# A delta-rule recurrence in a two-layer decoder: next token's sum by a scan, squares on ScalarE, pair products read back from DRAM

## The chip, the cores and the metric

The kernel runs on all 8 cores of one Trainium2 chip. The metric is the device time in microseconds of the slowest core, the median of several executions. Engines are named as in the profile: PE (TensorE), DVE (VectorE), ACT (ScalarE), POOL (GpSimd), SP (the queue that issues most DMAs).

## The reference, cut to what matters

The model is a decoder of two layers on x (16, 128, 128). Each layer is attention, then a second block that uses a context, then a feed-forward part, each followed by a layer norm. The change lies wholly in the second block of the first layer, a recurrence over the 128 tokens:

```python
lr = 1.0 / X.shape[-1]                      # 1/128
def step(W, x_t):                           # W (b, o, i): 16 matrices of 128 x 128
    pre = jnp.einsum('boi,bi->bo', W, x_t)
    y_t = jax.nn.sigmoid(pre)
    dW = jnp.einsum('bo,bi->boi', y_t, x_t) - (y_t ** 2)[..., None] * W
    return (W + lr * dW, y_t)
_, m_traj = lax.scan(step, W_init, jnp.swapaxes(X, 0, 1))
```

W is never formed. With a_t = 1 - lr y_t^2, the sum for a later token t, p_t = W x_t, obeys p_t <- a_s p_t + y_s lr (x_s . x_t) for each step s before it. Only dot products of tokens ("grams", lr x_s . x_t) are needed.

## The kernel before, in words

All 8 cores compute the whole first-layer attention and the whole recurrence for all 16 batches; from the second norm on each core has its own 2 batches. The recurrence keeps output channels on the 128 partitions and, in the free dimension, token by batch (`XTt`, `YT`).

The 128 tokens are cut into NBLK = 16 blocks of C = 8 tokens. An engine's program is `blocks(...)`: `slot(k, j)` for k = 0..15 with j = k % 2, written out by hand; only semaphores order the engines against each other.

**Ahead of the blocks** an inner `nc.Block()` transposes x, computes W0 x (`W0X`), the grams of every pair of tokens of a batch (`GF`, kept by DVE in L689 for the far products) and clears buffers. Where it ends, all engines meet (the branch at L581) before the main `nc.Block()` begins.

**Inside a block** a step s = 0..7 goes round between DVE and ACT. ACT makes y = sigmoid(pm[s]) (L883) and copies it into `YT` (L885). DVE computes sq = -lr y^2 (L934), gt = pair gram times y for the n = 7-s later tokens (L936), qt = (1+sq) pm for the next token and then for the rest (L941), adds both for the next token (L949), rescales the coefficients `CF` (L941, 16 (s+1) elements) and adds for the rest (L958). All of it in SBUF. The pair grams of a block, `GB`, come from POOL (`products`, 7 multiplications of x with itself per block, L565), one PE matmul with a constant matrix (`broadcast`, L791) and an ACT copy (`keep_gb`, L870).

**Between two blocks** lies a chain: the last `CF` on DVE -> PE transpose (L812) -> ACT copy `cTk` (L879) -> PE matmul `np` (L816) -> DVE add into `pm` (L925, L926) -> sigmoid. Beside it DVE multiplies `rp`, the far part, by the decay (`t0`, L916), takes a reciprocal (L921), POOL makes `U` (L768), PE transposes it (L824), ACT keeps it as `uTk` (L890, queued between the sigmoids of s = 0 and s = 1), and SP sends it into `UT` (L779, 12 times).

**Near and far grams.** In even slots PE computes the grams with the blocks that follow (`grams`, L796, from the contiguous copy `xblk` that POOL makes in `stationary`, L575); ACT copies them out (L895) and POOL masks them (`gm`, L750 and L754). In odd slots from k = 3 to 13 PE computes the far part for the next two blocks: W0 x (L801, L802), 16 matmuls with `GF` and `UT` (L856) and one with `uTk` (L860), which ends in `rp_ready`; `t0` of the next block waits for that. At the end of an even slot PE runs 40 dummy matmuls (`keep_clock`, L132).

Of the kernel before, what the change touches and what calls it, by code (L numbers as in the profile page):

```python
# [53 lines left out]
def decoder_program(nc, a, out):  # L54
    with ExitStack() as ctx:
# [469 lines left out]

        def recurrence(XTt, YT, more_loads):
            s_ = lambda what: sem(f"rec_{what}")
            w0x_ready, w0x_kept, padded = s_("w0x_ready"), s_("w0x_kept"), s_("padded")
# [8 lines left out]
            ut_landed = [s_(f"ut_landed{i}") for i in range(2)]
            CB = C * B
            FAR = NBLK - 4
            NG = B * C * (C - 1) // 2  # L540
            first = [sum(B * (C - 1 - r) for r in range(s)) for s in range(C)]
            with ExitStack() as scope:
# [15 lines left out]
                def products(k, j):
                    if k >= NBLK:
                        return  # L560

                    need(nc.gpsimd, gb_ready, k - 1)
                    for s in range(C - 1):
                        n = C - 1 - s
                        ins = nc.gpsimd.tensor_tensor(  # L565
                            prod[:, j, first[s]:first[s] + B * n].rearrange("p (t b) -> p t b", b=B),
                            XTt[:, bass.ds(C * k + s, 1), :].to_broadcast([P, n, B]),
                            XTt[:, bass.ds(C * k + s + 1, n), :], ALU.mult)
                    ins.then_inc(prod_ready, 1)


                def stationary(k, j):
                    if k >= NBLK:
                        return
# [164 lines left out]
                def _(pool):  # L739
# [4 lines left out]
                    def slot(k, j):  # L744
# [993 lines left out]
```

## Time and profile before

| | us |
|---|---|
| median of 3 runs | 565.6 (565.48 to 566.03) |
| profiled execution, span of the slowest core (6) | 564.5 |
| other cores' spans | 558.6 to 563.3 |
| main Block of the recurrence, first to last step | 252.9 to about 418 |
| DVE busy over the whole span | 425.9 (75%) |
| ACT / POOL / PE busy | 365.3 / 175.5 / 480.9 |

The span runs from a core's first to its last instruction; about 1.1 us of the median lies outside it. Every row below is of core 6. A row of the timeline gives start, length, engine, line, operation, output and inputs, and in brackets idle time before it and what ended it. "xN" means N merged instructions.

### The profile page before, as it was taken

The numbers are of one execution on the slowest core, as the hardware profiler recorded it, in microseconds if no ns is written. First come the engines' busy times: TensorE is split into PE (matmuls) and PEld (weight loads), VectorE is DVE, ScalarE is ACT, GpSimd is POOL, SyncE is SP. The second block draws the span as 40 slices with busy tenths as digits, with TensorE's granted clock in tenths as the row PEclk, the third lists the DMA queues.
The fourth block names the chain that finished last, engine by engine and source line by source line (L and its number), as shares of the span: only waits on it lengthen the run. The fifth ranks groups of instructions, "written<-read, shape, count | busy, mean of one in ns | idle before, by whom it ended". The sixth has DMA issues, their size and how long they took to land. (4 is left out here: it accounts for less than half of the span.)

```text
span 564.5 us, 9720 instructions; the slowest of 8 cores (558.6 to 564.5 us)
## 1 busy us (share of the span) xinstructions
PE 480.9 (85%) x2471; PEld 369.0 (65%) x2471; DVE 425.9 (75%) x2092; ACT 365.3 (65%) x1247; POOL 175.5 (31%) x284
## 2 busy tenths in 40 slices
PE   6999999999999999874577978878759189898995
PEld 3787888888888887662366766557534147465894
DVE  1699888999899998468888878878877865263764
ACT  1699999999999999434444444444434539282762
POOL 0135334333444234156234234233103760000000
PEclk8899999999999999987667657567689579687999
DMA  8770000000000000060000000000000000000000
GB/s 165 210 227 1 1 1 2 1 2 0 2 0 2 1 1 1 21 228 1 10 5 7 10 6 5 12 5 6 0 2 0 1 0 2 0 2 1 1 1 10
DMA packets 6718, 13.45 MB, mean 24 GB/s; under 512 B 2148, under 2 KB 4904, under 8 KB 5896
## 3 DMA queue, kind: packets, MB, share of 16 engines
q1 hardware_dynamic: 6584, 12.32, 7.7%
q10 hardware_dynamic: 80, 0.52, 0.4%
q8 instruction: 20, 0.33, 0.2%
q14 instruction: 34, 0.28, 0.2%
HBM read 11.93 MB, written 0.13 MB: 21 GB/s over the span
## 5 line engine op out<-in xcount | busy, mean ns | idle before, releaser
L234 POOL TENSOR_TENSOR a_P<-a_P,a_rl 128x512 f32<-128x512 f32 x64 | 66.7, 1042 | 123.1 <-DVE a_rl L478 123.1
L387 ACT ACTIVATE a_P<-a_E,a_least 128x128 f32<-128x128 f32 x256 | 99.9, 396 | 0.0
L883 ACT ACTIVATE rec_CF<-rec_pm 128x16 f32<-128x16 f32 x128 | 27.7, 216 | 67.6 <-DVE rec_pm L949 49.4
L485 DVE CUSTOM_DVE_ANT_0 a_E<-a_sp,causal 128x128 f32<-128x128 f32 x256 | 58.0, 283 | 0.4 <-PE a_sp L139 0.4
L437 DVE TENSOR_TENSOR a_ZL<-a_zp,a_ZH 128x512 fp32r<-128x512 f32 x57 | 39.5, 692 | 17.4 <-ACT a_ZH L373 15.5
L387 ACT ACTIVATION_READ_ACCUMULATOR a_P<-a_E,a_least 128x1 f32 x256 | 49.1, 192 | 0.0
L504 DVE TENSOR_TENSOR a_PTL<-a_tp,a_PTH 128x512 fp32r<-128x512 f32 x64 | 43.6, 682 | 3.2 <-ACT a_PTH L413 3.0
L516 DVE TENSOR_TENSOR a_OL<-a_op,a_OH 128x512 fp32r<-128x512 f32 x64 | 43.6, 681 | 1.0 <-ACT a_OH L419 1.0
L419 ACT CAST a_OH<-a_op 128x512 fp32r<-128x512 f32 x64 | 37.8, 590 | 6.0 <-PE a_op L139 3.1
L322 PE MATMUL a_tp<-ident,a_P 128*128 128x128 f32 x256 | 38.5, 272 | 0.7 <-POOL a_P L234 0.7
L856 PEld LDWEIGHTS rec_rp<-rec_GF,rec_UT 128*128 128x128 f32 x192 | 38.9, 310 | 0.0
L856 PE MATMUL rec_rp<-rec_GF,rec_UT 128*128 128x16 f32 x192 | 38.3, 349 | 0.0
L413 ACT CAST a_PTH<-a_tp 128x512 fp32r<-128x512 f32 x64 | 37.8, 591 | 0.3 <-PE a_tp L322 0.3
L322 PEld LDWEIGHTS a_tp<-ident,a_P 128*128 128x128 f32 x256 | 31.7, 141 | 9.3 <-POOL a_P L234 1.5
L934 DVE SCALAR_TENSOR_TENSOR rec_sq<-rec_CF 128x16 f32<-128x16 f32 x128 | 30.2, 236 | 9.7 <-ACT rec_CF L883 6.3
L565 POOL TENSOR_TENSOR rec_prod<-XTt 128x112 f32<-128x112 f32 (+6 forms) x112 | 35.1, 350 | 2.1 <-ACT XTt L674 2.1
L941 DVE SCALAR_TENSOR_TENSOR rec_qt<-rec_sq,rec_pm 128x16 f32<-128x16 f32 (+5 forms) x208 | 34.6, 203 | 0.0
L1047 POOL TENSOR_TENSOR rstd<-rstd,half 128x4 f32<-128x4 f32 (+1 forms) x8 | 7.1, 890 | 88.1 <-DVE rstd L1503 67.0
L373 ACT CAST a_ZH<-a_zp 128x512 fp32r<-128x512 f32 x57 | 33.4, 586 | 1.2 <-PE a_zp L139 1.2
L812 PE MATMUL rec_ctp<-ident,rec_CF 128*128 128x128 f32 x15 | 6.3, 418 | 30.0 <-DVE rec_CF L941 30.0
L137 PE MATMUL a_op<-a_PTH,a_XSH 128*128 128x512 f32 x64 | 30.8, 481 | 0.3 <-DVE a_PTL L504 0.2
L941 DVE SCALAR_TENSOR_TENSOR rec_CF<-rec_sq,rec_CF 128x16 f32<-128x16 f32 (+7 forms) x128 | 29.6, 231 | 0.8 <-ACT YT L885 0.3
(322 smaller groups left out, 1372.5 us busy)
## 6 DMA issues: line engine op xcount, KB each, us to landing
DWT<-in_dwT SPq DMA_DIRECT2D x1, 1664.0 KB, 8.8
GP<-in_gpT SPq DMA_DIRECT2D x1, 1664.0 KB, 10.0
UP<-in_upT SPq DMA_DIRECT2D x1, 1664.0 KB, 13.5
CTXT<-in_ctxT SPq DMA_DIRECT2D x1, 1024.0 KB, 6.9
XT<-in_xT SPq DMA_DIRECT2D x1, 768.0 KB, 11.4
rec_UT<-rec_uTk SPq DMA_DIRECT2D x12, 64.0 KB
CTXT<-in_wk ACTq DMA_DIRECT2D x1, 512.0 KB, 6.5
RES<-in_wq SPq DMA_DIRECT2D x1, 512.0 KB, 9.5
```

The lines of the kernel that those rows point to most:

```text
L234: nc.gpsimd.tensor_tensor(Pb[:, n % 3], Pb[:, n % 3], rl[:, n % 2, :].unsqueeze(2).to_broadcast([P, HU, S]), ALU.mult).then_inc(pn_ready, 1)
L322: ins = nc.tensor.transpose(tp[n % 2][:, h, :], Pb[:, n % 3, h, :], ident[:])
L387: ins = nc.scalar.activation(Pb[:, n % 3, h, :], Eb[:, n % 2, h, :], ACT.Exp, scale=-1.0, bias=least[:, n % 2, h:h + 1], accum_out=total[: ...
L413: nc.scalar.copy(PTH[:, n % 2], tp[n % 2][:]).then_inc(pth_ready, 1)
L419: nc.scalar.copy(OH[:, n // 4 % 2, :, n % 4, :], op[n % 2][:]).then_inc(oh_ready, 1)
L437: nc.vector.tensor_tensor(ZL[:, m // 4 % 2, m % 4], z_bank(m)[:], ZH[:, m // 4 % 2, m % 4].bitcast(F32), ALU.subtract).then_inc(zl_ready, 1)
L485: ins = nc.vector.tensor_tensor_reduce(Eb[:, n % 2, h, :], sp[n % 2][:, h, :], nmask[:], 1.0, MOST, ALU.add, ALU.min, accum_out=least[:, n ...
L504: nc.vector.tensor_tensor(PTL[:, n % 2], tp[n % 2][:], PTH[:, n % 2].bitcast(F32), ALU.subtract).then_inc(ptl_ready, 1)
L516: nc.vector.tensor_tensor(OL[:, n // 4 % 2, :, n % 4, :], op[n % 2][:], OH[:, n // 4 % 2, :, n % 4, :].bitcast(F32), ALU.subtract).then_in ...
L565: ins = nc.gpsimd.tensor_tensor(prod[:, j, first[s]:first[s] + B * n].rearrange("p (t b) -> p t b", b=B), XTt[:, bass.ds(C * k + s, 1), :] ...
L856: ins = nc.tensor.matmul(rp[:, b, :], UT[:, b, :], GF[:, b, bass.ds(C * k + C, 2 * C)], start=False, stop=False, skip_group_check=True)
L941: decay = lambda to, src, m: nc.vector.scalar_tensor_tensor(to, sq[:, s % 2].unsqueeze(1).to_broadcast([P, m, B]), 1.0, src, ALU.add, ALU. ...
```

## The change

- **The step.** Four values stand side by side per batch. `YC` holds (0, -lr, y, y): ACT's sigmoid writes y twice (32 elements), and `coefs` and `fresh` are its last two columns. `W`, now in PSUM (one buffer per parity), holds for every token row (p, 0, gram with the token before, p). One `tensor_tensor_scan` of 64 elements over (multiply by YC, add W) leaves (1 - lr y^2) p + y g in every fourth element of `PN`, the next sigmoid's input. For the remaining n = 6-s tokens DVE still multiplies grams by y, decays the rows in place in PSUM, and adds both with every sum written twice (`both`, 32 n elements).
- **Squares** move from DVE to ACT (activation Square of y). The copy of y into `YT` moves from ACT (8 per block) to POOL (one per block, behind `U`).
- **Pair grams.** Block 0 still has products, a matmul and a copy. For blocks 1 to 15, SP stores the 8 x 16 x 8 diagonal block of `GF` (8 partitions) to DRAM, 15 DMAs in the inner Block behind `far_gram_kept`; in the main Block SP reads each back broadcast to all 128 partitions (4 KB each, 512 KB in all) into a ring of 3 (`GW`). ACT copies the band of neighbours into `W` (`keep_next`, 112 elements, behind s = 3) instead of `keep_gb` (448, behind s = 4).
- `products`, `stationary` (POOL) and `broadcast` (PE) are gone from the slots. Two memsets of `YC` are added on POOL in the inner Block, and two of `W` on DVE at the start of the main one.

The diff, cut to its core:

```diff
@@ ahead of the blocks
-                xblk = lsb("xblk", [P, 2, CB])
-                prod = lsb("prod", [P, 2, NG])
+                YC = lsb("YC", [P, 2, 1 + C, B, 4])
+                prod = lsb("prod", [P, NG])
+                GW = lsb("GW", [P, GRING, C, B, C])
+                coefs = lambda j, rows: YC[:, j, rows, :, 3]
+                fresh = lambda j, rows: YC[:, j, rows, :, 2]
...
@@ inner Block, sync
                         sp.wait_ge(c_loaded, 16)
+                        sp.wait_ge(far_gram_kept, quads)
+                        for k in range(1, NBLK):
+                            sp.dma_start(gstore[k], GF[C * k:C * k + C, :, C * k:C * k + C]).then_inc(g_stored[k > GFIRST], 16)
@@ main Block, buffers
+                W = [lps(f"W{i}", [P, C, B, 4]) for i in range(2)]
+                twice = lambda ap: ap.unsqueeze(3).to_broadcast(list(ap.shape) + [2])
@@ main Block, gpsimd
-                            stationary(k + 2, 0)
-                            stationary(k + 3, 1)
-                        else:
-                            products(k + 2, 1)
-                            products(k + 3, 0)
...
+                        pool.wait_ge(y_ready, C * k + C)
+                        nc.gpsimd.tensor_copy(YT[:, C * k:C * k + C, :], fresh(j, slice(1, 1 + C))).then_inc(yt_ready, 1)
@@ main Block, sync
+                    def window(k):
+                        sp.wait_ge(g_stored[k > GFIRST], 16 * (GFIRST if k <= GFIRST else NBLK - 1 - GFIRST))
+                        if k > GRING:
+                            sp.wait_ge(gt_ready, (C - 2) * (k - GRING + 1))
+                            sp.wait_ge(next_ready, k - GRING + 1)
+                        sp.dma_start(GW[:, k % GRING].rearrange("p s b t -> p (s b t)"),
+                                     gstore[k].rearrange("s b t -> (s b t)").unsqueeze(0).to_broadcast([P, C * B * C])
+                                     ).then_inc(g_landed[k % GRING], 16)
+                    for k in range(1, GRING + 1):
+                        window(k)
                     for k in range(FAR):
                         sp.wait_ge(ut_kept, k + 1)
                         sp.wait_ge(far_ready, k // 2 + 1)
                         sp.dma_start(UT[C * k:C * k + C, :, :], uTk[:, k % 2, :]).then_inc(ut_landed[k % 2], 16)
+                        if k:
+                            window(k + GRING)
@@ main Block, tensor (slot with j == 0)
-                            broadcast(k + 1, 1)
-                            broadcast(k + 2, 0)
@@ main Block, scalar
-                            nc.scalar.activation(CF[:, j, 1 + s, :], pm[:, s, :], ACT.Sigmoid).then_inc(y_ready, 1)
+                            nc.scalar.activation(YC[:, j, 1 + s, :, 2:4], PN[:, :, 3].unsqueeze(2).to_broadcast([P, B, 2]),
+                                                 ACT.Sigmoid).then_inc(y_ready, 1)
                             act.wait_ge(y_ready, C * k + s + 1)
-                            nc.scalar.copy(YT[:, bass.ds(C * k + s, 1), :], CF[:, j, 1 + s:2 + s, :]).then_inc(yt_ready, 1)
+                            nc.scalar.activation(sq[:, s % 2], YC[:, j, 1 + s, :, 2], ACT.Square, scale=LR ** 0.5).then_inc(sq_ready, 1)
...
-                            if s == 4 and k + 1 < NBLK:
-                                keep_gb(k + 1, 1 - j)
+                            if s == 3 and k + 1 < NBLK:
+                                keep_next(k + 1, 1 - j)
@@ main Block, vector
                         for s in range(C):
...
-                            nc.vector.scalar_tensor_tensor(sq[:, s % 2], y, -LR, y, ALU.mult, ALU.mult).then_inc(sq_ready, 1)
+                            if s < C - 1:
+                                dve.wait_ge(pr_ready, PER * k + min(s, C - 2) + 1)
+                                nc.vector.tensor_tensor_scan(
+                                    PN.rearrange("p b f -> p (b f)"), YC[:, j, 1 + s].rearrange("p b f -> p (b f)"),
+                                    w[:, s + 1].rearrange("p b f -> p (b f)"), 0.0, ALU.mult, ALU.add).then_inc(p_ready, 1)
+                                nc.vector.tensor_tensor(gt[:, s % 2, 0:n], pairs, y.unsqueeze(1).to_broadcast([P, n, B]),
+                                                        ALU.mult).then_inc(gt_ready, 1)
                             dve.wait_ge(sq_ready, C * k + s + 1)
-                                decay(qt[:, s % 2, 0:1], pm[:, s + 1:s + 2, :], 1).then_inc(q_ready, 1)
-                                decay(qt[:, s % 2, 1:n], pm[:, s + 2:C, :], n - 1).then_inc(qr_ready, 1)
-                                nc.vector.tensor_tensor(pm[:, s + 1, :], qt[:, s % 2, 0], gt[:, s % 2, 0], ALU.add).then_inc(p_ready, 1)
+                            if n > 0:
+                                decay(rows(s + 2), rows(s + 2), n).then_inc(q_ready, 1)
...
-                                nc.vector.tensor_tensor(pm[:, s + 2:C, :], qt[:, s % 2, 1:n], gt[:, s % 2, 1:n], ALU.add).then_inc(pr_ready, 1)
+                                nc.vector.tensor_tensor(both(s + 2), twice(rows(s + 2)), twice(gt[:, s % 2, 0:n]),
+                                                        ALU.add).then_inc(pr_ready, 1)
```

## Rows read from the trace of the kernel before

**Rows 1.** The costliest groups: busy, mean ns | idle before, releaser.
```profile
L883 ACT ACTIVATE rec_CF<-rec_pm 128x16 f32<-128x16 f32 x128 | 27.7, 216 | 67.6 <-DVE rec_pm L949 49.4
```
**Rows 2.** Chain of waits, 252 to 418 us: total, times, longest.
```profile
DVE rec_pm L925 <- PE rec_np L816: 18.6, 15, 1.4
```
**Rows 3.** Where line L916 (`t0`) runs: its 15 instructions.
```profile
L916 DVE TENSOR_TENSOR rec_t<-rec_rp,rec_CF x15: 291/292/292, 263.9 to 409.3; 128x128 f32<-128x128 f32 x15
```
**Rows 4.** Timeline of DVE: the end of block 4 and the start of block 5.
```profile
303.70 0.18 DVE L934 SCALAR_TENSOR_TENSOR rec_sq<-rec_CF 128x16 f32<-128x16 f32 x1
303.91 0.26 DVE L941 SCALAR_TENSOR_TENSOR rec_qt<-rec_sq,rec_pm 128x16 f32<-128x16 f32 x2
304.12 0.18 DVE L949 TENSOR_TENSOR rec_pm<-rec_qt,rec_gt 128x16 f32<-128x16 f32 x1
304.21 0.25 DVE L941 SCALAR_TENSOR_TENSOR rec_CF<-rec_sq,rec_CF 128x96 f32<-128x96 f32 x1
304.38 0.17 DVE L958 TENSOR_TENSOR rec_pm<-rec_qt,rec_gt 128x16 f32<-128x16 f32 x1
304.57 0.17 DVE L934 SCALAR_TENSOR_TENSOR rec_sq<-rec_CF 128x16 f32<-128x16 f32 x1
...
305.45 0.18 DVE L934 SCALAR_TENSOR_TENSOR rec_sq<-rec_CF 128x16 f32<-128x16 f32 x1
305.66 0.29 DVE L941 SCALAR_TENSOR_TENSOR rec_CF<-rec_sq,rec_CF 128x128 f32<-128x128 f32 x1
305.98 0.29 DVE L916 TENSOR_TENSOR rec_t<-rec_rp,rec_CF 128x128 f32<-128x128 f32 x1
306.19 0.24 DVE L921 RECIPROCAL rec_RA<-rec_CF 128x16 f32<-128x16 f32 x1
...
308.18 0.18 DVE L934 SCALAR_TENSOR_TENSOR rec_sq<-rec_CF 128x16 f32<-128x16 f32 x1 [0.17 <-ACT rec_CF L883]
```
**Rows 5.** Timeline of ACT in block 4: what stands between s = 0 and s = 1.
```profile
298.35 0.27 ACT L890 COPY rec_uTk<-rec_utp 128x128 f32<-128x128 f32 x1 [0.76 <-PE rec_utp L824]
```
**Rows 6.** Timeline of DVE in block 4: its two longest stretches.
```profile
299.71 0.86 DVE L934 SCALAR_TENSOR_TENSOR rec_sq<-rec_CF 128x16 f32<-128x16 f32 x1
...
301.54 0.82 DVE L941 SCALAR_TENSOR_TENSOR rec_qt<-rec_sq,rec_pm 128x16 f32<-128x16 f32 x2
```
**Rows 7.** Timeline of POOL in blocks 4 and 5.
```profile
299.42 1.12 POOL L750 TENSOR_TENSOR rec_gm<-rec_graw,rec_same 128x384 f32<-128x384 f32 x1 [3.33 <-ACT rec_graw L895]
...
306.93 4.41 POOL L565 TENSOR_TENSOR rec_prod<-XTt 128x112 f32<-128x112 f32 x14
```
**Rows 8.** Timeline of PE in blocks 4 and 5.
```profile
298.96 1.94 PE L791 MATMUL rec_gbp<-rec_prod,rec_lrs 128*128 128x448 f32 x4
...
306.00 0.33 PE L812 MATMUL rec_ctp<-ident,rec_CF 128*128 128x128 f32 x1 [2.45 <-DVE rec_CF L941]
...
307.20 0.56 PE L801 MATMUL rec_rp<-rec_W0XH,rec_identR 128*128 128x256 f32 x1
...
314.56 1.20 PE L860 MATMUL rec_rp<-rec_gm,rec_uTk 128*128 128x256 f32 x2
315.94 0.48 PE L812 MATMUL rec_ctp<-ident,rec_CF 128*128 128x128 f32 x1 [0.18 <-DVE rec_CF L941]
```
**Rows 9.** Windows, blocks 5 and 9: busy (count) per engine, granted clock, DMA.
```profile
306.00:316.00 10.00, 9.37 (x41) 8.49 (x41) 8.30 (x54) 4.21 (x19) 4.82 (x15) 0.52 0.01 2
...
348.00:358.00 10.00, 7.82 (x41) 6.89 (x41) 8.61 (x55) 4.32 (x19) 4.89 (x15) 0.63 0.03 7
```
**Rows 10.** Timeline where the inner Block ends and the main one begins.
```profile
251.86 0.68 DVE L689 TENSOR_SCALAR rec_GF<-rec_fgp 128x512 f32<-128x512 f32 x1
252.83 0.30 POOL L575 COPY rec_xblk<-XTt 128x128 f32<-128x128 f32 x1 [4.47 <-POOLq L581]
```
**Rows 11.** Timeline of SP's issues, 236 to 238 us, and its issues at L779.
```profile
236.44 0.33 SPq L594 DMA_DIRECT2D rec_same<-in_same  x1
236.82 0.43 SPq L596 DMA_DIRECT2D GP<-in_gpT  x1
...
L779 SPq DMA_DIRECT2D rec_UT<-rec_uTk x12: 613/614/776, 266.6 to 382.0; - x12
```

More of the change, by code:

```diff
@@ L41 @@
 LR = 1.0 / D
+GRING = 3
+GFIRST = 2
 EPS = 1e-5
@@ L539, in recurrence @@
             FAR = NBLK - 4
+            NEXT = B * (C - 1)
             NG = B * C * (C - 1) // 2
-            first = [sum(B * (C - 1 - r) for r in range(s)) for s in range(C)]
+            REST = NG - NEXT
+            first = [sum(B * (C - 2 - r) for r in range(s)) for s in range(C - 2)]
+            PER = C - 1
             with ExitStack() as scope:
@@ L552, in recurrence @@
                 UT = lsb("UT", [P, B, D])
-                CF = lsb("CF", [P, 2, 1 + C, B])
-                xblk = lsb("xblk", [P, 2, CB])
-                prod = lsb("prod", [P, 2, NG])
[L558 to L574, printed above, removed]
-                    nc.gpsimd.tensor_copy(xblk[:, j, :], XTt[:, bass.ds(C * k, C), :].rearrange("p t b -> p (t b)")
-                                          ).then_inc(xblk_ready, 1)
+                YC = lsb("YC", [P, 2, 1 + C, B, 4])
[3 more added lines that the diff above has]
+                fresh = lambda j, rows: YC[:, j, rows, :, 2]
                 with ExitStack() as inner:
@@ L614, in _ @@
                         pool.wait_ge(ln_xtt, quads)
-                        products(0, 0)
-                        stationary(0, 0)
+                        nc.gpsimd.tensor_tensor(prod[:, 0:NEXT].rearrange("p (t b) -> p t b", b=B), XTt[:, 0:C - 1, :], XTt[:, 1:C, :], ALU.mult)
+                        for s in range(C - 2):
+                            n = C - 2 - s
+                            ins = nc.gpsimd.tensor_tensor(
+                                prod[:, NEXT + first[s]:NEXT + first[s] + B * n].rearrange("p (t b) -> p t b", b=B),
+                                XTt[:, s:s + 1, :].to_broadcast([P, n, B]), XTt[:, s + 2:C, :], ALU.mult)
+                        ins.then_inc(prod_ready, 1)
                     @block.tensor
@@ L902, in _ @@
                 def _(dve):
+                    for w in W:
+                        ins = nc.vector.memset(w[:, :, :, 1], 0.0)
+                    ins.then_inc(zero_ready, 1)
                     def slot(k, j):
+                        w = W[j]
+                        rows = lambda s: w[:, s:C, :, 3]
+                        both = lambda s: w[:, s:C, :, 0:4:3]
                         if k == 0:
-                            high, low = [w[:, :, 0:C].bitcast(F32).rearrange("p b t -> p t b") for w in W0X]
-                            nc.vector.tensor_tensor(pm[:, 0, :], high[:, 0, :], low[:, 0, :], ALU.add).then_inc(p_ready, 1)
-                            nc.vector.tensor_tensor(pm[:, 1:C, :], high[:, 1:C, :], low[:, 1:C, :], ALU.add).then_inc(pr_ready, 1)
+                            high, low = [v[:, :, 0:C].bitcast(F32).rearrange("p b t -> p t b") for v in W0X]
+                            nc.vector.tensor_tensor(PN[:, :, 3], high[:, 0, :], low[:, 0, :], ALU.add).then_inc(p_ready, 1)
+                            nc.vector.tensor_tensor(both(1), twice(high[:, 1:C, :]), twice(low[:, 1:C, :]), ALU.add).then_inc(pr_ready, 1)
                         else:
@@ L929, in slot @@
+                            nc.vector.tensor_tensor(both(1), twice(np_[:, 1:C, :]), twice(t0[:, 1:C, :]), ALU.add).then_inc(pr_ready, 1)
                         for s in range(C):
[L930 removed]
+                            n = C - 2 - s
+                            y = fresh(j, 1 + s)
+                            square = sq[:, s % 2].unsqueeze(1)
                             dve.wait_ge(y_ready, C * k + s + 1)
[L933 to L934 removed]
```

125 lines of the change are left out of this document (68 added, 57 removed).

## The prediction

> **What bounds the kernel now.** I read the page first, for where DVE and ACT wait for each other, then the chain of waits between 252 and 418 us, then the timelines of a pair of blocks (4 and 5), one engine after the other, and last the place where the main Block begins. The chain that ended last begins only after the recurrence, so it cannot price this change; the recurrence has to be read from its own rows.
>
> The recurrence is serial. ACT is idle for 67.6 us ahead of its 128 sigmoids, 49.4 of them until DVE's add for the next token [rows 1], and DVE is idle 18.6 us in 15 waits for the matmul between blocks [rows 2]. `t0` runs 15 times from 263.9 to 409.3, so a block takes (409.3 - 263.9)/14 = 10.39 us [rows 3]. The transposes at 306.00 and 315.94 give 9.94 us for the odd block 5 [rows 8]; two blocks take 20.8, so an even one takes about 10.8.
>
> Three things make up a block. An undisturbed step takes 0.88 us: 303.70 to 304.57 to 305.45 [rows 4]. The passage between blocks takes 2.73 us, 305.45 to 308.18 [rows 4]. The first step is longer, about 1.3 us, because the sigmoid of s = 1 stands behind the copy of `uTk`, which waited for PE until 298.35 [rows 5]. In even blocks POOL's two mask multiplications come on top: while L750 runs from 299.42 to 300.54 [rows 7], a DVE instruction of 0.18 takes 0.86, and a pair later takes 0.82 instead of 0.26 [rows 6]. I price that at 0.68 + 0.56 = 1.24 us a block.
>
> PE is a second bound, hidden in the odd blocks. In block 5 its far products begin at 307.20 and end at 314.56 + 1.20 = 315.76; the next transpose starts at 315.94 when DVE is done [rows 8]. PE has 0.18 us to spare there. The granted clock of this stretch is 0.52, near the lower of the two levels (1.2 GHz), and PE is busy 9.37 of 10 us. In block 9 the mean is 0.63 and PE is busy 7.82 [rows 9].
>
> **The stores.** The inner Block's last work is the gram copy that ends at 251.86 + 0.68 = 252.54. POOL, idle for 4.47 us, starts together with everyone else at 252.83 [rows 10]: the end of the Block is a meeting of all engines. The change puts 15 DMA issues on SP behind exactly this last copy, so nothing covers them and the meeting waits for SP. An issue costs at least 0.33 us and 0.43 behind another one [rows 11], with 0.05 from the end of one to the next (236.44 + 0.33 to 236.82). The issue of `UT` costs 0.61. That one cuts its transfer into 128 short runs on 8 partitions, which is what a store of an 8 x 16 x 8 block is, so I take 0.61 + 0.04 = 0.65 and 15 x 0.65 = 9.8 us. The bounds are 15 x 0.38 = 5.7 (the cheapest row) and 15 x 0.82 = 12.3 (the dearest of the 12). The transfers themselves run behind the issues.
>
> **The new step on DVE.** A slot of DVE (start to start, no wait between) is 0.09 us for 16 elements and 0.17 for 96 (the rows at 304.12, 304.21 and 304.38, [rows 4]), so 0.074 + 0.001 N. A dependent instruction comes 0.12 after the slot of what it needs: the first of the two decays starts at 303.91, the add that reads it at 304.12, and 0.21 - 0.09 = 0.12. The trace has no scan. It cannot be below 0.14 us for 64 elements. Dearest per element is the reciprocal, 0.24 against 0.17 for 16 elements, 0.0044 more each [rows 4], which would make it 0.42. I take 0.20, near the low end, since multiply and add are cheap but each needs the last result.
>
> The Trainium skill ("DVE: opcode table, instruction layouts, handler registers and perf-mode slots", section 6) says that the built-in scan runs at half throughput; by it the slot would be an estimated 0.074 + 0.128 = 0.20. No row here shows it.
>
> A step has scan, `gt` (16n), decay (16n), coefficients (16(s+1)) and the doubled add (32n), and the next scan needs the finished add: 0.20 + 4 x 0.074 + 0.12 + 0.064 n + 0.016 (s+1) = 0.616 + 0.064 n + 0.016 (s+1), with n = 6-s. That gives 1.02, 0.97, 0.92, 0.87, 0.82, 0.78 for s = 0 to 5. DVE does two instructions fewer a step, but writes more elements and cannot let the doubled add trail. Step 6 has no rows left and goes by the chain: scan 0.20 + 0.12, sigmoid 0.216 + 0.03, together 0.57. Steps 1 to 6 sum to 4.93 against 6 x 0.88 = 5.28, some 0.4 us a block. The square on ACT stands 0.02 behind the sigmoid and lasts about 0.2, ready before DVE has done scan and `gt` (0.20 + 0.17); behind the last token it takes the place of the 0.21 of 305.45 to 305.66 and is worth nothing. Step 0 stays at 1.3 where `uTk` bounds it.
>
> **POOL against DVE.** The masks remain. With the matmuls of L791 gone (1.94 us, [rows 8]), the second mask follows the first at once. Instructions that read sums from PSUM have one SBUF operand; `gt` and the coefficients still have two. In order, `gt` of step 2 meets the first mask (about 0.5 lost) and the coefficients of step 2 the second (0.45): about 1.0 instead of 1.24. The Trainium skill ("SBUF — State Buffer") says that a DVE instruction with two SBUF inputs contends with a GpSimd instruction that reads SBUF, for its whole length. The 0.86 above agrees. The bounds are 0 and 1.24.
>
> **Sum by blocks.**
> - Even blocks 2 to 14: 0.4 + 0.24 = 0.6 each, 7 x 0.6 = -4.2.
> - Odd blocks 3, 5, 7 at the low clock: DVE would need 2.2 + 1.3 + 4.9 + 0.55 = 8.95, but PE needs 9.76 (306.00 to 315.76). The gain is the 0.18 to spare: 3 x 0.2 = -0.6.
> - Odd blocks 9, 11, 13, at a partly high clock: PE is through earlier, DVE bounds, the products (4.41 us of POOL, [rows 7]) no longer disturb it: from 9.9, as in block 5, to 9.0 in two of them, less in block 13, which has half the products: -1.7.
> - Blocks 0 and 1, with products beside both, no far products, and masks in block 0: about -2.2.
> - Block 15: -0.2. The last copy of `YT` on POOL hides behind the last coefficients but for 0.1.
> - Start: two memsets on DVE and two copies on ACT for one: +0.2.
> - Clock: 9.8 us of idle PE ahead of block 0, and a gap behind the dummy matmuls of each even slot that grows from 2.45 [rows 8] by up to 1.94, less the shortening of the block. A transpose is 0.33 at one level and 0.48 at the other [rows 8]; three such PE steps in a passage cost 0.3 to 0.45. I allow 0.9 in all.
>
> -8.9 + 9.8 + 0.2 + 0.9 = +2.0. Against the profiled execution, 564.5 + 2.0 = 566.5 us of span; with the 1.1 outside it, 567.6 against the median of 565.6.
>
> Covered and costing nothing: POOL's memsets of `YC` (it is idle 4.47 us there), `keep_next` (112 elements in a pause of ACT), and the reads into `GW`, three blocks (30 us) ahead except for block 1, whose read is needed some 5 us into block 0. SP's `UT` issues wait only for conditions that hold by then.
>
> **Rivals.**
> - *The issues are cheap* (0.33 + 0.05 each, or POOL's masks hardly meet the new DVE work). For: a transfer of 64 KB was issued in 0.33. Against: the row of `UT`. Then 5.7 in place of 9.8: -2.1, 563.5; with the masks at nothing, 7 us less: about 557. It is faster from where 15 issues cost less than 7.8 us, the recurrence's net gain. Chance 0.31.
> - *The two cancel*, within 1.1 us. Issue of 0.48 to 0.57. Chance 0.17.
> - *The recurrence gives little*: the scan at 0.42 puts 0.22 on six steps of 16 blocks, where DVE bounds (10 blocks' worth, the odd low-clock ones have slack): +13, 580. Against: nothing slow in a multiply and add. Chance 0.05.
> - *PSUM operands are dearer.* Some 18 of DVE's instructions a block touch PSUM. At 0.065 each on 13 blocks it would be +15 us, 583. Reading PSUM costs nothing here: `t0` with `rp` takes 0.29, as the coefficients in SBUF [rows 4]. Writing it by DVE no row shows. Chance 0.04. The Trainium skill ("VectorE: DVE Perf Modes", the TRN2 errata) gives 58 cycles of fixed cost from SBUF and 120 from PSUM; the reads here do not agree.
> - *The read for block 1 is late*: 128 reads of one 4 KB piece. Each us late is one us, once: 568 to 572. Chance 0.06, with what follows.
>
> **The numbers.** My case, slower by 0.2% to 1.3%, has 0.37; it is the likeliest, its own range is 566.7 to 573. A difference below 0.2% (1.1 us) is what a measurement of this kernel can't tell from none. Slower in all 0.37 + 0.05 + 0.04 + 0.06 = 0.52, same 0.17, faster 0.31. The range takes in issues from 0.38 to 0.82 with the masks kept, and half of what their loss could give: 561 to 573.
>
> **What would show it.** 15 issues on SP from 252.6 on and all engines starting near 262; step starts 1.0 falling to 0.8 and 0.57 at the end; odd blocks at 0.5 clock near 9.8 with `t0` waiting for L860's successor; a scan of about 0.29 in length. I am wrong if the issues take under 0.5 us, if an odd block at the low clock is under 9.6, or if even blocks lose nothing to POOL.

## The result and the profile after

The changed kernel takes 576.2 us (575.61 to 576.58, four runs) against 565.5 us for the kernel before on the same chip: 1.0187 times as long, interval 1.0172 to 1.0202. The forecast was 567.6 us, range 561 to 573. The direction was right, the size was not: +10.7 us in place of +2.0.

The page of the changed kernel's profiled execution, its span, and its rows for the sigmoid (L900) and the scan (L965):
```profile
span 574.4 us, 9762 instructions; the slowest of 8 cores (567.6 to 574.4 us)
...
L900 ACT ACTIVATE rec_YC<-rec_PN 128x32 f32<-128x32 f32 x128 | 29.8, 233 | 60.0 <-DVE rec_PN L965 40.9
...
L965 DVE TENSOR_TENSOR_SCAN rec_PN<-rec_YC,rec_W 128x64 f32<-128x64 f32 x112 | 32.2, 287 | 14.1 <-ACT rec_YC L900 3.3
```
ACT is idle for 60.0 us ahead of its sigmoids where [rows 1] has 67.6. That difference is no gain of its own: the square and more copies now stand on ACT. The time between sigmoids is what counts, and for it the slowest cores of the two executions are laid side by side, in five stretches:

| stretch | before | after | difference |
|---|---|---|---|
| start to end of the last gram copy | 252.5 | 253.3 | +0.8 |
| to the start of the main Block | 0.3 | 11.6 | +11.3 |
| to the first sigmoid | 1.5 | 2.3 | +0.8 |
| first to last sigmoid | 163.0 | 161.9 | -1.1 |
| after the last sigmoid | 147.2 | 145.3 | -1.9 |

The sum is +9.9, the difference of the spans (564.5 and 574.4). So the meeting of the engines costs more than all of the loss, and the recurrence gives back next to nothing. (The first and the last stretch hold the same code in both kernels. Over all eight cores their means are 249.9 and 250.5, and 146.7 and 145.6.)

**The meeting.** SP's timeline from the inner Block's end, then the first instructions of DVE and PE in the main one (core 0; start, duration, in brackets the idle time):
```profile
252.64 0.68 DVE L695 TENSOR_SCALAR rec_GF<-rec_fgp 128x512 f32<-128x512 f32 x1
...
253.40 10.63 SPq L596 DMA_DIRECT2D gstore<-rec_GF  x15
...
264.78 1.29 SPq L780 DMA_DIRECT2D rec_GW<-gstore  x3
...
264.90 0.30 DVE L924 MEMSET rec_W<- 128x128 f32 x2 [11.57 <-PEq L576]
...
264.83 1.83 PE L807 MATMUL rec_gp<-rec_prod,rec_lrs 128*128 128x448 f32 x2 [12.54 <-PEq L576]
```
The last copy ends at 253.32. SP issues for 10.63 us, and every engine stands for 11.6 where it stood for 0.3 [rows 10]. DVE's idle time is put down to PE's sequencer, but it ends with SP's row. PE comes out of it at the lower clock: its first pair of matmuls takes 1.83 us, 0.99 in the kernel before, which makes up the +0.8 to the first sigmoid.

**An undisturbed step.** DVE's timeline in block 5, steps 2 to 4 and the passage to block 6:
```profile
321.04 0.33 DVE L993 TENSOR_TENSOR rec_W<-rec_W,rec_gt 128x160 f32<-128x160 f32 x1
321.48 0.29 DVE L965 TENSOR_TENSOR_SCAN rec_PN<-rec_YC,rec_W 128x64 f32<-128x64 f32 x1
321.68 0.25 DVE L977 TENSOR_TENSOR rec_gt<-rec_GW,rec_YC 128x64 f32<-128x64 f32 x1
321.85 0.22 DVE L981 SCALAR_TENSOR_TENSOR rec_W<-rec_sq,rec_W 128x64 f32<-128x64 f32 x1
321.98 0.24 DVE L981 SCALAR_TENSOR_TENSOR rec_YC<-rec_sq,rec_YC 128x48 f32<-128x48 f32 x1
322.13 0.29 DVE L993 TENSOR_TENSOR rec_W<-rec_W,rec_gt 128x128 f32<-128x128 f32 x1
322.52 0.29 DVE L965 TENSOR_TENSOR_SCAN rec_PN<-rec_YC,rec_W 128x64 f32<-128x64 f32 x1
...
326.27 0.42 DVE L981 SCALAR_TENSOR_TENSOR rec_YC<-rec_sq,rec_YC 128x128 f32<-128x128 f32 x1 [0.36 <-ACT rec_sq L905]
326.82 0.38 DVE L943 TENSOR_TENSOR rec_t<-rec_rp,rec_YC 128x128 f32<-128x128 f32 x1
```
Three things are to be seen. The scan's slot is 0.20, 321.48 to 321.68. Behind the doubled add, which ends at 321.37, the scan starts only at 321.48, a gap of 0.11. And the passage is dear: DVE waits 0.36 for the square, the last coefficients take 0.42 and `t0` 0.38, where [rows 4] has 0.29 and 0.29 and no wait. Scan to scan, steps 0 to 5 of this block take 1.19, 1.11, 1.04, 1.00, 0.95 and 0.90. Block 15 has neither masks nor a copy of `uTk` in the way, so there whole blocks can be laid side by side: from sigmoid to sigmoid its seven steps were 1.05, 0.95, 0.92, 0.89, 0.87, 0.88 and 0.88, and are 0.67, 1.19, 1.10, 1.05, 1.01, 0.95 and 0.89. That is 6.43 before and 6.86 now: undisturbed, the new step is the slower one.

**Where the recurrence won and lost.** First to last sigmoid, mean of the eight cores, split by the place in the block:

| | before | after | difference |
|---|---|---|---|
| steps from the sigmoid of s = 0 to that of s = 2, 16 blocks | 40.52 | 31.53 | -8.99 |
| the five steps behind them | 82.25 | 84.74 | +2.50 |
| the 15 passages, sigmoid of s = 7 to the next one of s = 0 | 39.95 | 44.73 | +4.78 |
| first to last sigmoid | 162.72 | 161.01 | -1.71 |

All of the gain is at the start of a block. Behind a late sigmoid of s = 1 one scan is now enough for the next sigmoid, and in odd blocks POOL's products are gone (step 1 of block 5 fell from 1.50 to 0.60; beside the products of [rows 7] an `sq` of 0.18 had taken 0.35 there). The rest of the block and the passage give it back. On the two slowest cores (6 before, 0 after) the passages went from 40.3 to 45.6 and the steps from 122.7 to 116.3. Part of the passages' loss is the clock. The transpose and the two matmuls behind it, out of block 8, in the kernel before and in the changed one:
```profile
348.00 0.33 PE L812 MATMUL rec_ctp<-ident,rec_CF 128*128 128x128 f32 x1 [1.28 <-DVE rec_CF L941]
348.77 0.46 PE L816 MATMUL rec_np<-rec_gm,rec_cTk 128*128 128x128 f32 x2 [0.45 <-ACT rec_cTk L879]
...
358.21 0.49 PE L822 MATMUL rec_ctp<-ident,rec_YC 128*128 128x128 f32 x1 [2.83 <-DVE rec_YC L981]
359.15 0.77 PE L826 MATMUL rec_np<-rec_gm,rec_cTk 128*128 128x128 f32 x2 [0.45 <-ACT rec_cTk L894]
```
Before, the granted clock was 1.00 there (345.5 to 350) and this passage took 2.36; now it is 0.50 from the transpose on (358.2 to 359.95), and the passage takes 3.06. Blocks 10 and 12 show the same.

**Even and odd blocks.** Windows of blocks 4 and 5 (busy time and count of PE, PEld, DVE, ACT, POOL; granted clock; DMA):
```profile
306.20:316.80 10.60, 6.12 (x51) 4.57 (x51) 8.19 (x38) 4.90 (x21) 2.57 (x4) 0.82 0.36 113
316.80:326.80 10.00, 9.52 (x41) 8.54 (x41) 7.53 (x37) 4.38 (x19) 0.85 (x2) 0.50 0.01 2
```
And PE's timeline through them:
```profile
310.35 2.41 PE L139 MATMUL rec_ctp<-still 128*128 128x128 bf16 x40
316.80 0.49 PE L822 MATMUL rec_ctp<-ident,rec_YC 128*128 128x128 f32 x1 [4.04 <-DVE rec_YC L981]
...
325.52 1.20 PE L868 MATMUL rec_rp<-rec_gm,rec_uTk 128*128 128x256 f32 x2
326.75 0.49 PE L822 MATMUL rec_ctp<-ident,rec_YC 128*128 128x128 f32 x1
```
PE stands idle for 4.04 us ahead of the transpose, 2.45 before [rows 8], and the clock falls to 0.50, the lower level (1.2 GHz), for the whole odd block. Its far products end at 325.52 + 1.20 = 326.72 and the transpose starts at 326.75: in this block PE has no slack at all (0.18 before). DVE's last coefficients end at 326.27 + 0.42 = 326.69, so neither engine waits for the other by more than 0.03.

**The masks.** DVE and POOL in block 4:
```profile
311.12 0.48 DVE L977 TENSOR_TENSOR rec_gt<-rec_GW,rec_YC 128x64 f32<-128x64 f32 x1
311.53 0.22 DVE L981 SCALAR_TENSOR_TENSOR rec_W<-rec_sq,rec_W 128x64 f32<-128x64 f32 x1
311.66 0.65 DVE L981 SCALAR_TENSOR_TENSOR rec_YC<-rec_sq,rec_YC 128x48 f32<-128x48 f32 x1
...
310.48 1.00 POOL L753 TENSOR_TENSOR rec_gm<-rec_graw,rec_same 128x384 f32<-128x384 f32 x1 [2.79 <-ACT rec_graw L915]
311.43 0.77 POOL L757 TENSOR_TENSOR rec_gm<-rec_graw,rec_same 128x256 f32<-128x256 f32 x1
```
`gt` loses 0.23 and the coefficients 0.41, both with two inputs in SBUF. The decay of `W` between them, which reads its sums from PSUM, keeps its 0.22 although the masks run. The step takes 1.70 in place of 1.05: 0.65 a block.

### The profile page after: what moved, and what is told of

Same layout as the page of the kernel before. It is cut to its first block and busy times, and to the rows that moved or that the text cites. A ratio compares the mean times of both kernels' runs of the same rounds, so it can differ in the third digit from the quotient of the medians.

```text
span 574.4 us, 9762 instructions; the slowest of 8 cores (567.6 to 574.4 us)
## 1 busy us (share of the span) xinstructions
PE 473.6 (82%) x2481; PEld 371.5 (65%) x2481; DVE 417.0 (73%) x1838; ACT 366.3 (64%) x1248; POOL 144.5 (25%) x181
## 5 line engine op out<-in xcount | busy, mean ns | idle before, releaser
L241 POOL TENSOR_TENSOR a_P<-a_P,a_rl 128x512 f32<-128x512 f32 x64 | 66.6, 1040 | 122.7 <-DVE a_rl L485 122.7
L900 ACT ACTIVATE rec_YC<-rec_PN 128x32 f32<-128x32 f32 x128 | 29.8, 233 | 60.0 <-DVE rec_PN L965 40.9
L981 DVE SCALAR_TENSOR_TENSOR rec_YC<-rec_sq,rec_YC 128x16 f32<-128x16 f32 (+7 forms) x128 | 39.7, 310 | 5.8 <-ACT rec_sq L905 5.8
L965 DVE TENSOR_TENSOR_SCAN rec_PN<-rec_YC,rec_W 128x64 f32<-128x64 f32 x112 | 32.2, 287 | 14.1 <-ACT rec_YC L900 3.3
L864 PEld LDWEIGHTS rec_rp<-rec_GF,rec_UT 128*128 128x128 f32 x192 | 42.3, 334 | 0.0
L864 PE MATMUL rec_rp<-rec_GF,rec_UT 128*128 128x16 f32 x192 | 41.2, 365 | 0.0
L822 PE MATMUL rec_ctp<-ident,rec_YC 128*128 128x128 f32 x15 | 7.3, 484 | 37.5 <-DVE rec_YC L981 37.4
L764 POOL TENSOR_TENSOR rec_U<-rec_YC,rec_RA 128x128 f32<-128x128 f32 x14 | 7.1, 504 | 101.5 <-DVE rec_RA L948 101.5
L905 ACT ACTIVATE rec_sq<-rec_YC 128x16 f32<-128x16 f32 x128 | 29.4, 230 | 4.1
L822 PEld LDWEIGHTS rec_ctp<-ident,rec_YC 128*128 128x128 f32 x15 | 3.0, 199 | 44.4 <-DVE rec_YC L981 44.4
```

The source lines that it names most:

```text
L241: nc.gpsimd.tensor_tensor(Pb[:, n % 3], Pb[:, n % 3], rl[:, n % 2, :].unsqueeze(2).to_broadcast([P, HU, S]), ALU.mult).then_inc(pn_ready, 1)
L864: ins = nc.tensor.matmul(rp[:, b, :], UT[:, b, :], GF[:, b, bass.ds(C * k + C, 2 * C)], start=False, stop=False, skip_group_check=True)
L981: decay = lambda to, src, m: nc.vector.scalar_tensor_tensor(to, square.to_broadcast([P, m, B]), 1.0, src, ALU.subtract, ALU.mult, reverse0 ...
```

## Experiments

Each is against the kernel before on the same chip (565.61 to 565.85 us), 3 to 5 rounds. Differences to the change are taken from its 576.2 us above; a run's interval reaches 0.6 to 2.4 us to either side, so the smaller differences rest on the traces. "Recurrence" is first to last sigmoid on the slowest core, unless a mean of all cores is named.

**1. The stores without the meeting.** In the changed kernel the 15 issues go to SP's program of the main Block.
```diff
 # SP, inner Block
-sp.wait_ge(far_gram_kept, quads)
-for k in range(1, NBLK):
-    sp.dma_start(gstore[k], GF[C*k:C*k+C, :, C*k:C*k+C])...
 # SP, main Block
+for k in range(1, 6): store(k)
+window(1); window(2)
+for k in range(6, NBLK): store(k)
+window(3)
-for k in range(1, GRING + 1): window(k)
```


> The changed kernel with its 15 stores moved from the inner Block to SP's program in the main Block (five, then the reads for blocks 1 and 2, then ten, then the read for block 3). Theory (the meeting of the engines waits for SP's 15 issues): the gap between the end of the inner Block's work and the first step falls from 11.5 us to about 0.35, and the time from 576.2 to 565.0 to 567.0, where up to 2 us come back because the read for block 1 now lands behind step 3 of block 0. Rival (the gap is the transfers or the longer recurrence, not the issues): the gap goes but the wait turns up in block 0, and the time stays above 572.

565.3 us, 0.9998 [0.9986, 1.0009]. 10.9 us come back. Block 0 pays a part, as ACT's row there shows:
```profile
263.30 0.36 ACT L892 COPY rec_W<-rec_GW 128x112 f32<-128x112 f32 x1 [2.38 <-DMA rec_GW<-gstore]
```
The read for block 1 stands behind five stores and lands late; this copy holds up the sigmoid behind it, so that the step takes 3.16 in place of 1.04 and the next one 0.59 in place of 0.99: 1.7 us. The step before takes 2.30 in place of 1.76 for another reason: both masks meet two-input instructions of DVE there (`gt` 1.02, coefficients 0.65). Block 0 is 2.2 us longer in all.

**2. The stores alone.** The same 15 issues at the same place in the kernel before, read by nobody.
```diff
+sp.wait_ge(far_gram_kept, quads)
+for k in range(1, NBLK):
+    sp.dma_start(gstore[k], GF[C*k:C*k+C, :, C*k:C*k+C])...
```


> The kernel before with nothing changed but the 15 stores of GF's diagonal blocks added behind the last gram copy; nothing reads them. Theory: the meeting is 11.2 us later and nothing else changes, so 565.5 + 11.2 = 576.7 (575.5 to 577.5), and granted clock of block 0 falls. Rival (part of the gap comes from other edits of the change): under 574.

575.0 us, 1.017 [1.014, 1.0199], +9.4 us, a little under the expected 575.5 to 577.5. From the last gram copy to the first sigmoid it takes 13.8 us, as in the change (13.9, and 1.8 before), so the stores cost 12.0; the last stretch is 2.2 shorter here (145.0 for 147.2), and nothing shows that the stores have a part in that. The two runs agree from both sides that the place of the stores is the whole loss. What the rest of the change is worth is small, 1 to 2 us by its recurrence, which run 1 spends again in block 0.

**3. Elements 16 bytes apart, alone.** `YC` keeps y and its coefficient among four interleaved values. Here `CF` of the kernel before is laid out like that, and nothing else is changed.
```diff
-CF = lsb("CF", [P, 2, 1 + C, B])
+CF = lsb("CF", [P, 2, 1 + C, B, 4])[:, :, :, :, 3]
```


> The kernel before with CF spread out so that its elements lie 16 bytes apart, as the changed kernel has them in YC; all else is as before. Theory (DVE reads and writes elements 16 bytes apart more slowly): the coefficient scaling of 128 elements takes 0.38 instead of 0.29 us, t0 too, so each passage is 0.18 longer (15 x 0.18 = 2.7 us) and steps grow by up to 0.05; 568 to 571. Where PE bounds the odd blocks some of it comes on top all the same, as the passage is serial. Rival (the longer instructions of the changed kernel have to do with PSUM or with the doubled output and not with the layout): 565.5, no difference.

576.2 us, 1.0201 [1.018, 1.0223]: +10.6 us, and the recurrence 173.5 in place of 163.0. Only 568 to 571 was expected: the passages were foreseen, the steps hardly. In means of all cores the passages pay 3.4 us and the steps 7.4; the seven steps of block 15 go from 6.43 to 6.90. ACT pays as well, a sigmoid takes 232 ns in place of 216. The group of `t0` (count, shortest, median and longest ns):
```profile
L916 DVE TENSOR_TENSOR rec_t<-rec_rp,rec_CF x15: 377/382/385, 264.3 to 418.6; 128x128 f32<-128x128 f32 x15
```
291 to 292 became 377 to 385 [rows 3], with the same 128 elements, of which one operand has the new step. It costs this instruction about 0.09 us.

**4. More dummy matmuls** for PE's gap.
```diff
-keep_clock(ctp[:], 40, D)
+keep_clock(ctp[:], 70, D)
```


> The changed kernel with 70 instead of 40 dummy matmuls at the end of each even slot. Theory (PE's idle gap, grown to about 3 us, keeps the granted clock at its lower level in the passages and the odd blocks): the clock of the odd blocks rises above 0.50, passages of 3.06 us fall towards 2.6 and the odd blocks from 10.05 towards 9.7; 571 to 574. Rival (the clock does not follow the dummies, or the dummies delay the transpose behind them): 576 to 578.

574.8 us, 1.0168 [1.0147, 1.0188]. PE in blocks 4 and 5, and the window of block 5:
```profile
310.41 4.76 PE L139 MATMUL rec_ctp<-still 128*128 128x128 bf16 x70
316.79 0.39 PE L822 MATMUL rec_ctp<-ident,rec_YC 128*128 128x128 f32 x1 [1.62 <-DVE rec_YC L981]
```
```profile
316.76:326.26 9.50, 8.45 (x40) 7.57 (x40) 7.54 (x37) 4.39 (x19) 0.84 (x2) 0.60 0.01 2
```
The gap fell from 4.04 to 1.62, the clock of the odd block rose from 0.50 to 0.60 and the block went from 10.0 to 9.5, counted between transposes. What became shorter is the passage into it, 2.64 in place of 3.06. From its first sigmoid to that of block 6 the block still takes 9.92 (9.95 in the change), although PE is through with its far products 0.60 us before the transpose: DVE bounds it too. In all 1.4 us by the medians, less than the two intervals can tell apart and outside the expected 571 to 574; the recurrence is 1.1 us shorter in the mean of all cores (159.9 for 161.0), all of it in passages out of even blocks.

**5. One add in place of the doubled one.**
```diff
-nc.vector.tensor_tensor(both(s + 2), twice(rows(s + 2)), twice(gt[:, s % 2, 0:n]), ALU.add)
+nc.vector.tensor_tensor(rows(s + 2), rows(s + 2), gt[:, s % 2, 0:n], ALU.add)
```


> The changed kernel whose add writes each sum once (the fourth element of a row) and not also the first, so the first element of later rows goes stale and the outputs differ. Theory (a step ends with DVE's add, which is paid by the element): 16 n elements fewer, 0.001 us each, so steps 0 to 5 shrink by 0.10, 0.08, 0.07, 0.05, 0.03, 0.02, together 0.35 a block; it counts in the ten blocks that DVE bounds, not in the six odd ones where PE does: 572 to 573.5. Rival (the steps are bound by the way over ACT or by instruction starts): 576.

574.1 us, 1.0139 [1.0097, 1.0181]: 2.1 us less than the change, within that interval; the recurrence, mean of all cores, is 157.6 in place of 161.0. The undisturbed steps are 1.08, 1.02, 0.98, 0.95, 0.91 and 0.88. The edit leaves the first element of each row stale, so it prices the second copy of each sum and is no kernel to use.

**6. The order of the scan's waits.** The wait for y, met long before by ACT's sigmoid, moves behind the wait for the sums, which DVE's own doubled add meets last of all.
```diff
-dve.wait_ge(y_ready, C * k + s + 1)
 if s < C - 1:
     dve.wait_ge(pr_ready, PER * k + min(s, C - 2) + 1)
     if s == 0:
         dve.wait_ge(next_ready, k + 1)
+dve.wait_ge(y_ready, C * k + s + 1)
```


> The changed kernel with the scan's wait for the rows written ahead of its wait for y, and nothing else. The scan starts 0.11 us after the end of the doubled add, where other dependent instructions start 0.03 to 0.04 after. Theory (a wait on another engine that stands between costs this): the gap falls to 0.04, 6 steps in 10 blocks, about 4 us: 572. Rival (the 0.11 belongs to the scan's start, or to the two waits together, whatever their order): 576, same gap.

571.4 us, 1.0105 [1.0066, 1.0145], 4.8 us less than the change; the recurrence is 155.6 us in the mean of all cores, 5.4 less. DVE's timeline of a doubled add and the scan behind it:
```profile
317.49 0.33 DVE L994 TENSOR_TENSOR rec_W<-rec_W,rec_gt 128x160 f32<-128x160 f32 x1
317.86 0.29 DVE L966 TENSOR_TENSOR_SCAN rec_PN<-rec_YC,rec_W 128x64 f32<-128x64 f32 x1
```
The sigmoid that the scan also waits for began at 317.14 and took 0.23, so the add is what it waits for. 317.49 + 0.33 = 317.82, and the gap is 0.04 in place of 0.11. Six steps of 13 blocks at 0.07 make 5.5 us, an estimate.

**7. The sums in SBUF.**
```diff
-W = [lps(f"W{i}", [P, C, B, 4]) for i in range(2)]
+W = [lsb(f"W{i}", [P, C, B, 4]) for i in range(2)]
```


> The changed kernel with the row buffers W in SBUF instead of PSUM. Theory (a DVE instruction with two SBUF operands is held up by a POOL multiplication that reads SBUF; with its rows in PSUM only two kinds of instruction are): step 3 of even blocks grows from 1.70 towards 2.2 and step 2 too, +0.5 in each of 8 blocks, no difference elsewhere: 579 to 581. Rival (PSUM operands are dearer in themselves): undisturbed steps shrink below 1.18 to 0.90, under 575.

584.8 us, 1.0342 [1.0302, 1.0382]: 8.6 us more than the change (579 to 581 was expected). DVE under the masks:
```profile
313.15 0.21 DVE L981 SCALAR_TENSOR_TENSOR rec_YC<-rec_sq,rec_YC 128x32 f32<-128x32 f32 x1
313.27 1.13 DVE L993 TENSOR_TENSOR rec_W<-rec_W,rec_gt 128x160 f32<-128x160 f32 x1
314.51 0.62 DVE L965 TENSOR_TENSOR_SCAN rec_PN<-rec_YC,rec_W 128x64 f32<-128x64 f32 x1
```
The doubled add takes 1.13 in place of 0.33 and the scan 0.62 in place of 0.29; that step takes 2.16 in place of 1.16, where the masks cost 0.65 in the change. Undisturbed steps suffer too, 1.25, 1.16 and 1.10 for the first three, since in SBUF the 16-byte step costs and in PSUM it does not (an undisturbed decay of 80 elements of `W` takes 0.32 here and 0.24 there).

**8. The square back on DVE.**
```diff
-nc.scalar.activation(sq[:, s % 2], YC[:, j, 1 + s, :, 2], ACT.Square, scale=LR ** 0.5)
+nc.vector.scalar_tensor_tensor(sq[:, s % 2], y, LR, y, ALU.mult, ALU.mult)
```


> The changed kernel with the square made by DVE behind the scan, as one more instruction of 16 elements, and not by ACT. Theory (DVE bounds the steps, ACT is ready in time except behind the last token): each step grows by a slot of about 0.10, 7 steps, and the passage shrinks by about 0.1, so +0.5 in the ten blocks that DVE bounds: 580 to 582. Rival (the way over ACT bounds the steps): 573 or less.

587.7 us, 1.0391 [1.0352, 1.0431]: 11.5 us more than the change, steps of 1.28, 1.20, 1.15, 1.09, 1.04 and 1.02. It was expected at 580 to 582. The square belongs on ACT in a step. Nor does the passage gain by having it on DVE (3.13 out of block 5, 3.09 in the change), as it stands there behind the coefficients of the step before.

**9. Three edits at once:** stores in the main Block (three ahead of the read for block 1, one ahead of that for block 2, block 0's copy of the sums at s = 6), the wait order, and 70 dummies.
```diff
-if s == 3 and k + 1 < NBLK: keep_next(k + 1, 1 - j)
+if s == (3 if k else 6) and k + 1 < NBLK: keep_next(k + 1, 1 - j)
```


> The changed kernel with the stores in the main Block (three, then the read for block 1 at once, and the neighbours' copy for block 1 behind step 6 instead of 3), the waits ordered so that y comes last, and 70 dummies. Theory (the parts add up): 565.3 of the kernel with the stores moved, less 2.2 for the late read, less 4.8 for the order, less 1.5 for the dummies: 557 (556 to 560). Rival (the gains overlap, since odd blocks are bound by PE): 560 to 563.

561.0 us, 0.9909 [0.9881, 0.9938]: faster than the kernel before. The parts were expected to add up to 557 (556 to 560); they do not. The recurrence is 155.7 us in the mean of all cores, where 6 alone has 155.6. Block 0 takes 10.70 for 10.17 there: the copy no longer waits, but both masks meet DVE as in run 1 (a step of 2.23 for 1.69). The dummies give 0.5 in the passages, not 1.1.

**10. The coefficients in a buffer of their own,** on top of 9. ACT copies y into it once a step.
```diff
-coefs = lambda j, rows: YC[:, j, rows, :, 3]
+CFc = lsb("CFc", [P, 2, 1 + C, B])
+coefs = lambda j, rows: CFc[:, j, rows, :]
...
+nc.scalar.copy(CFc[:, j, 1 + s, :], YC[:, j, 1 + s, :, 2]).then_inc(cf_ready, 1)
```


> The same with the coefficients in a contiguous buffer of their own, into which ACT copies each y behind its square; the scan's operands stay 16 bytes apart. Theory (elements 16 bytes apart cost DVE time): the last scaling and t0 fall from 0.38 to 0.29, 0.18 a passage, and the steps by up to 0.05, 0.25 a block in all: 6 us below the kernel without it, 551 to 554. Rival (the added copy makes ACT or the transpose behind it late and eats the gain): no better than without.

**553.5 us, 0.9787 [0.9761, 0.9813]**, the fastest of all: 12 us under the kernel before and 22.7 under the change; the recurrence takes 150.9 us. Of the 7.5 us to run 9, 4.9 are in the recurrence (155.8 there) and 2.4 behind the last sigmoid (147.4 and 145.0), where the edit changes nothing. DVE's timeline, the scans of steps 3 to 6 and the passage:
```profile
317.28 0.28 DVE L1004 TENSOR_TENSOR rec_W<-rec_W,rec_gt 128x128 f32<-128x128 f32 x1
317.59 0.29 DVE L975 TENSOR_TENSOR_SCAN rec_PN<-rec_YC,rec_W 128x64 f32<-128x64 f32 x1
...
318.48 0.29 DVE L975 TENSOR_TENSOR_SCAN rec_PN<-rec_YC,rec_W 128x64 f32<-128x64 f32 x1
...
319.30 0.29 DVE L975 TENSOR_TENSOR_SCAN rec_PN<-rec_YC,rec_W 128x64 f32<-128x64 f32 x1
...
320.06 0.29 DVE L975 TENSOR_TENSOR_SCAN rec_PN<-rec_YC,rec_W 128x64 f32<-128x64 f32 x1
...
320.96 0.29 DVE L991 SCALAR_TENSOR_TENSOR rec_CFc<-rec_sq,rec_CFc 128x128 f32<-128x128 f32 x1 [0.45 <-ACT rec_sq L913]
321.29 0.29 DVE L952 TENSOR_TENSOR rec_t<-rec_rp,rec_CFc 128x128 f32<-128x128 f32 x1
```
Scan to scan this is 0.89, 0.82 and 0.76. The prediction's formula has 0.87, 0.82 and 0.78 for these steps: it holds for them now that the coefficients are contiguous and the waits in order. The first three steps of an undisturbed block are 1.12, 1.04 and 0.96 against 1.02, 0.97 and 0.92; `gt` still reads y at the wide step there, and its 96 elements take 0.31 where 0.25 was the price before. The last coefficients and `t0` are back at 0.29. The passage out of block 5 is 2.95, against 2.81 before: the last coefficients start 0.59 behind the sigmoid's start, 0.46 before, as the square comes from ACT.

**11. More dummies in the kernel before.**
```diff
-keep_clock(ctp[:], 40, D)
+keep_clock(ctp[:], 60, D)
```


> The kernel before with 60 instead of 40 dummies. Theory (odd blocks of the kernel before are within 0.2 us of PE's bound at the low clock, and passages are 0.45 shorter at the high one): with less idle PE the clock rises earlier, 562 to 564.5. Rival (before has little idle PE and the clock does not move): 565.5.

566.0 us, 1.0012 [0.9994, 1.003], where 562 to 564.5 was expected. No gain. In the kernel before the passages out of blocks 8, 10 and 12 took 2.36 already; with more dummies those out of blocks 2, 4 and 6 come down to it (from 2.72, 2.60 and 2.47, means), but blocks 3 and 5 grow by about 0.1 each and the passage out of block 14 by 0.3. The recurrence is 162.5 for 162.7.

## Why the prediction missed

- **The failed step is "Sum by blocks", -8.9 us.** The recurrence gave 1.1 on the slowest cores (mean over all cores: 162.7 to 161.0). On the slowest cores the seven even blocks 2 to 14 were forecast at -4.2 and measured +0.2; blocks 9, 11 and 13 -1.7 and +0.3; blocks 0 and 1 -2.2 and -1.6; blocks 3, 5 and 7 -0.6 and -0.4; block 15 -0.2 and +0.4. Two terms of it were wrong, the price of a slot and the passage.
- **The slots were priced by rows of another layout.** Steps forecast at 1.02, 0.97, 0.92, 0.87, 0.82 and 0.78 measured 1.19, 1.11, 1.04, 1.00, 0.95 and 0.90, each 0.12 to 0.17 over. The slot formula took its prices from rows of contiguous operands, and the diff puts y and the coefficients in fields 2 and 3 of four. Run 3 gives the price of that layout, +10.6 us in the kernel before; run 10 gets 4.9 us of the recurrence back by undoing it for the coefficients alone.
- **The wait order was not in the sum.** The 0.12 between a slot and the instruction that needs it was taken from rows where the gap behind the end is small. The scan's gap behind the doubled add is 0.11 us; with 0.04 in its place the kernel is 4.8 us faster (run 6).
- **The passage was priced at no change,** and the 15 passages cost 5.3 us on the slowest cores (40.3 to 45.6). That of block 4 went from 2.67 to 3.06, that of block 5 from 2.81 to 3.09. In the latter the last coefficients start 0.13 later behind their sigmoid, since "worth nothing" was wrong for the square on ACT, and take 0.13 longer. `t0` grew by 0.09, but runs beside the transpose. Out of blocks 8, 10 and 12, where the clock was high before, 0.45 each comes on top, the difference of [rows 8]'s two levels in the passage (2.81 and 2.36 before).
- **Even block 4 fell by 0.08 us in place of 0.6, odd block 5 by 0.13 for 0.2.** The second is luck. The forecast had DVE ready after 8.95 and PE as the bound; DVE itself needed 9.9 (run 4, where PE is done early and the block is no shorter).
- **None of the three signs of being wrong came up.** Issues took over 0.5 us, odd blocks over 9.6, and even blocks did lose to POOL. No sign asked whether the steps and the passage had their price; the 0.57 for the last step (0.90 measured; the short step, 0.60, stands behind the sigmoid of s = 1) would have told.
- **The stores were forecast in place and kind.** 15 x 0.65 = 9.8 was forecast; the issues took 655 ns (one 824) and 0.05 between them, 10.6 in all, and the meeting 11.3. The 0.04 for the gap and the way from the last issue to the main Block were too small; the main Block began near 265, not 262. The rival of cheap issues is out.
- **The clock:** 0.9 was allowed. The start shows 0.8 (also in run 2, and not in run 1). The passages out of blocks 8, 10 and 12 show 0.45 each, 1.4 in all, and 70 dummies get 1.1 us of passages back in run 4. The term was right in kind and under its size.
- **The scan at 0.20 was right:** 0.20 measured, 0.287 long (0.29 forecast). The rule of the Trainium skill ("DVE: opcode table, instruction layouts, handler registers and perf-mode slots", section 6), half throughput, gives the same slot here. The rival of a dear scan is out.
- **POOL against DVE:** the mechanism and the two instructions were right, the loss was 0.65 a block and not 1.0. This error of 0.35 in each of seven even blocks was in the change's favour; had the masks cost 1.0, the forecast would have been further off. As the Trainium skill has it ("SBUF — State Buffer", "SBUF: two separate sides"), the instructions with two SBUF inputs lose; run 7 turns the sums into such inputs and the step goes to 2.16.
- **The rival that PSUM operands are dearer is out:** PSUM is worth 8.6 us here. The fixed costs of 58 and 120 cycles in the Trainium skill ("VectorE: DVE Perf Modes", the TRN2 errata) do not show as a difference in these runs: [rows 3] has 291 to 292 ns for `t0`, which reads `rp` from PSUM, and [rows 4] 0.29 us for coefficients of the same 128 elements, all in SBUF.
- **The late read for block 1** was no cost in the change itself, but did come when the stores moved behind the meeting (run 1).
- **Open:** 1.9 us less behind the last sigmoid, in code that is the same in both kernels. It came in run 1 (145.6) and run 2 (145.0) as well, with stores in either place. The mean of all cores there is 146.7 before and 145.6 after, and between 144.5 (run 10) and 147.3 (run 11) in the runs. What does it was not tried; until then a difference of 1 or 2 us between medians says nothing of the recurrence.

## What to carry to other kernels

Price an instruction by a row with the same memory layout: a step of 16 bytes between fp32 elements in SBUF cost 10.6 us in the kernel before, more than the 8.9 that the new algorithm was to save, while the running sums had the same step in PSUM at no cost that shows. Try the order of the waits of an instruction on the critical chain: here it was worth 0.07 us each time to wait for the late result first and for the one long there last. And keep DMA issues out of the end of a Block, where all engines wait for the queue that issues them. When a rewrite moves the time little, look for losses and gains that cancel: here the stores cost about 11 us, and the change, freed of them, of its layout and of its wait order, makes the kernel 2% faster than it was. Take the passages between blocks apart as carefully as the steps: a gain of 6.4 us in the steps met a loss of 5.3 in the passages.

## What the runs showed of the hardware

- DVE with one fp32 operand in SBUF at a step of 16 bytes: 128 elements 0.29 to 0.38 us (two such operands up to 0.42), 112 elements 0.27 to 0.34, 96 elements of `gt` 0.25 to 0.31. Rows in PSUM at the same step show no such cost: 80 elements of `W` take 0.24, and 80 contiguous ones in SBUF 0.23.
- ACT's sigmoid of 16 elements takes 216 ns into contiguous SBUF and 232 at a step of 16 bytes (run 3).
- The scan waits for the doubled add of its own engine, which is late, and for ACT's sigmoid, long done. With the wait for the add last it starts 0.11 us after the add's end, with the wait for the sigmoid last 0.04. Why was not tried.
- An issue of a store of 8 partitions x 16 x 8 elements holds SP for 0.655 us, and the end of the inner Block waits for it (11.6 us of standing engines behind 15 of them, 0.3 without).
- A PE idle for 4.04 us was followed by a whole block at 0.50 of full clock; idle for 1.62 us, by one with a mean of 0.60 (blocks 4 and 5 in both). A transpose and the two matmuls behind it took 0.33 and 0.46 at 1.00, 0.49 and 0.77 at 0.50.
